# A decoder layer on one core: V as the stationary operand of P times V on column halves, retention sums from high and low parts, and a pair's exponentials ahead of its copies on ScalarE

## The chip, the cores and the metric

One core of one Trainium2 chip runs the whole program in one launch. The metric is the device time of that launch in microseconds (us); the kernel before took 610.33 us (median of 3 runs, 609.69 to 611.58).

## The reference

The input x is 8 batches of 256 tokens of width 128. Three blocks follow, each ahead of a residual add: causal attention with 16 heads of width 64 and a sigmoid gate per token and head; a retention layer (16 heads of width 8, keys and values from ctx, decay mask); and a mixture of 12 experts of which each token takes 3.

```python
sim = einsum('bhid,bhjd->bhij', q, k) * SCALE              # 16 heads of 64, causal
out = sigmoid(x @ Wg) * einsum('bhij,bhjd->bhid', softmax(sim), v)
x = x + out @ Wout
scores = einsum('bhsd,bhtd->bhst', xpos(q), xpos(k)) * D   # retention, 16 heads of 8
x = x + einsum('bhst,bhtd->bhsd', scores, ctx heads)
x = x + sum over the top 3 experts of cw * (gelu(x @ Wup + bup) @ Wdown + bdown)
```

## The kernel before

The instruction streams of the five engines are written out by hand and meet only through semaphores; each engine runs its own stream in order. A batch is two tiles of 128 tokens (T = 2), its heads are taken in 8 pairs, and a batch is 8 **steps** (s = 0 to 7), one pair a step. In a step of TensorE (`step`, L845) stand, in this order: the scores of pair s (`scores`: two mask matmuls, L710, that open the PSUM banks, then L716), the projection of Q and K of pair s+1 (`qk_of`, L676), the turn of the probabilities of pair s-1 (`turn`, L729, six transposes), the product with V of pair s-2 (`weigh`, L742) and the turn of the scaled result of pair s-3 (`o_turn`, L754). The mask matmul that opens a step marks its start in the trace; below, T3 is the start of step 3.

The other blocks are laid into the steps of the next batch. With `prev` the batch before: its last pairs are weighed in steps 0 and 1, its output projection (`project`, L803) runs in step 2 and the start of step 3, the retention sums (`state`, L816 and L817) in steps 4 and 5, the logits of the experts in step 7. With `older`: the counting of slots in steps 0 and 1. So seven times over the work of one batch overlaps with that of the one before it, each time 48.5 us apart; after the last batch the rest of it runs alone (the tail). Then the expert tiles run, and at the end the results are gathered.

VectorE's step (L1158): the row maxima of pair s (`maxima`, L1034 and L1035); then, by step, `choose`, `route_b`, a retention read-out (`read_state`, L1091), the second residual (L1099 and what follows), or `deviation` (an inverse square root of 12 small instructions, L971 to L976, each waiting for the one before it) with the logits' scaling (`route_a`, L1111); then `normalise` of pair s-2 (L1048 to L1050); then the copies of V, the first residual (L1076), the other read-out. ScalarE's step: the copy of Q and K of pair s+1 (L534), the copies of the turned probabilities of pair s-1 (L548), the four exponentials of pair s (L541, L542), the copy of the turned result of pair s-3 (L553). The softmax sums come from a column of ones beside V, so V has 65 columns per head.

GpSimd runs per batch: `queries` (rotation, L406 to L411), `retained` (sums over the products, L434 to L438), `keep` (L473), `pack` (L454), `outer` for the next batch (rotation of the keys, then the outer products `kv`, L423, 2 x 128x1024), `dispatch` (six indirect DMAs, L465). PE's `gates` in step 0 waits for `route_a`'s first instruction (v_lg), because both use the PSUM bank xb.

The instructions that the change touches hang together by these waits:

```python
def scores(b, s): wait(pe, a_P, at(b, PAIRS, s - 1)) ...      # L703: exponentials of s-2 done
def turn(b, s):   pe.wait_ge(a_P, s + 1); wait(pe, a_PT, s)   # L722, L724
def gates(...):   pe.wait_ge(v_lg, at(older, 1, 1))           # L765
def state(b,0,0): pe.wait_ge(v_x1, ...); pe.wait_ge(p_kv, ...)# L811, L812
```

Of the kernel before, what the change touches and what calls it, by code (L numbers as in the profile page):

```python
# [21 lines left out]
VW = DH + 1  # L22
# [57 lines left out]
def decoder(nc, x, ctx, norm_w, wq, wkv, wout, wg, f_wg, f_wup, f_bup, f_wdown, f_bdown, tables, out):  # L80
    with ExitStack() as stack:
# [35 lines left out]
        ones = sb("ones", [P, P])  # L117
        st6 = sb("st6", [P, NT, 6])
# [10 lines left out]
        v_sb = sb("v_sb", [P, T, H, VW])  # L129
        nmx = sb("nmx", [P, 2, 2, 2])  # L130
        p_sb = sb("p_sb", [P, 2, 2, BLOCKS * P])
        pT = sb("pT", [P, 2, 2, BLOCKS * P])
        rr = sb("rr", [P, T, 2])
        rg = sb("rg", [P, T, 2])
        o_sb = sb("o_sb", [P, 2, T, P])
# [16 lines left out]
        kv = sb("kv", [P, T, 2, HALF])  # L152
# [51 lines left out]
        wup_hi = sb("wup_hi", [P, 2, HID], F32R)  # L204
        wup_lo = sb("wup_lo", [P, 2, HID], F32R)
# [28 lines left out]
        def score_place(w, h):  # L234
# [15 lines left out]
        pe_S, pe_T, pe_PV, pe_OT, pe_Z, pe_XT, pe_G, pe_V, pe_OUT, pe_RET, pe_XN, pe_LG = (  # L250
            sem(n) for n in ("pe_S", "pe_T", "pe_PV", "pe_OT", "pe_Z", "pe_XT", "pe_G", "pe_V", "pe_OUT",
                             "pe_RET", "pe_XN", "pe_LG"))
        v_nm, v_split, v_xlo, v_norm, v_V, v_x1, v_x2, v_xn2, v_ret, v_xc3, v_xn3, v_lg, v_dl, v_xrn, v_chain = (
            sem(n) for n in ("v_nm", "v_split", "v_xlo", "v_norm", "v_V", "v_x1", "v_x2", "v_xn2", "v_ret", "v_xc3", "v_xn3",
                             "v_lg", "v_dl", "v_xrn", "v_chain"))
        a_P, a_PA, a_qk, a_hi_wv, a_PT, a_oT, a_V, a_xT, a_xN, a_ge, a_xn3T, a_el = (
            sem(n) for n in ("a_P", "a_PA", "a_qk", "a_hi_wv", "a_PT", "a_oT", "a_V", "a_xT", "a_xN", "a_ge", "a_xn3T", "a_el"))
        p_kv, p_q, p_sum, p_ret, p_pack, p_keep, p_cell, p_chain = (
            sem(n) for n in ("p_kv", "p_q", "p_sum", "p_ret", "p_pack", "p_keep", "p_cell", "p_chain"))
# [101 lines left out]
        def _(pool):  # L361
# [63 lines left out]

            def retained(b):
# [48 lines left out]
            outer(0)  # L475
            with pool.Fori(0, B - 1) as i:
# [30 lines left out]
        def _(act):  # L507
# [28 lines left out]
            def probs(b, s):  # L536
                act.wait_ge(v_nm, at(b, PAIRS, s + 1))
                w = s % 2
                for h in (1, 0):
                    k, n = score_bank(w, h), score_place(w, h)  # L540
                    act.activation(p_sb[:, w, h, 0:P], sc[:, k, S:S + P], ACT.Exp, bias=nmx[:, w, 0, n:n + 1])  # L541
                    act.activation(p_sb[:, w, h, P:3 * P], sc[:, k, 0:S], ACT.Exp,  # L542
                                   bias=nmx[:, w, 1, n:n + 1]).then_inc(a_PA if h else a_P, 1)

            def pT_out(b, s):
                act.wait_ge(pe_T, at(b, PAIRS, s + 1))
                for h in range(2):
                    ins = act.activation(pT[:, s % 2, h, :], tb[h][:, 0:BLOCKS * P], ACT.Copy)  # L548
                ins.then_inc(a_PT, 1)

            def oT_out(b, s):
                act.wait_ge(pe_OT, at(b, PAIRS, s + 1))
                act.activation(oT[:, s, :, :].rearrange("p t i -> p (t i)"), zb[:, 0:S], ACT.Copy).then_inc(a_oT, 1)  # L553

            def v_out(b, n, src, t, half):
                act.wait_ge(pe_V, at(b, 4, n))
                act.activation(v_sb[:, t, half * 8:half * 8 + 8, 0:DH], src[:, :].rearrange("p (h d) -> p h d", h=8), ACT.Copy).then_inc(a_V, 1)

            def step(cur, prev, nxt, s):
# [7 lines left out]
                if (w := lagged(cur, prev, s, 1)) and (cur is not None or s < 1):  # L567
                    pT_out(*w)
# [7 lines left out]
                if (w := lagged(cur, prev, s, 3)) and (cur is not None or s < 3):  # L576
                    oT_out(*w)
# [6 lines left out]
                if prev is not None:  # L584
                    if s == 7:
# [77 lines left out]
        def _(pe):  # L663
# [15 lines left out]
            def qk_of(b, s, turned, nxt):  # L679

                wait(pe, a_oT, turned)
# [18 lines left out]
            def scores(b, s):  # L700
# [3 lines left out]
                if b == 0 and s == 0:  # L704
                    pe.wait_ge(consts, 5)
                    pe.wait_ge(consts_v, 5)
# [13 lines left out]
            def turn(b, s):  # L720
# [6 lines left out]
                for h in range(2):  # L727
                    for k in range(BLOCKS):
                        ins = pe.transpose(tb[h][:, k * P:(k + 1) * P], p_sb[:, s % 2, h, k * P:(k + 1) * P], ident[:, :])  # L729
                ins.then_inc(pe_T, 1)  # L730

            def weigh(b, s):
# [5 lines left out]
                for h in range(2):  # L738
                    for qt_, blocks in ((0, (0,)), (1, (1, 2))):
                        for n, k in enumerate(blocks):  # L740
                            c = (qt_ * 2 + h) * VW
                            ins = pe.matmul(ob[:, c:c + VW], pT[:, s % 2, h, k * P:(k + 1) * P],  # L742
                                            v_sb[:, n, 2 * s + h, :], start=(n == 0), stop=(n == len(blocks) - 1))
                ins.then_inc(pe_PV, 1)

            def o_turn(b, s, qk_out_of, nxt):
                pe.wait_ge(v_norm, at(b, PAIRS, s + 1))

                wait(pe, a_qk, qk_out_of)
                wait(pe, a_oT, at(b, PAIRS, s))  # L750
                if nxt is not None:
                    x_T(nxt)
                for t in range(T):
# [581 lines left out]
```

## Time and profile before

| what | value |
|---|---|
| median of 3 runs | 610.33 us |
| the profiled execution itself | 611.33 us, its span 609.6 us |
| PE busy | 519.3 us (85%), 3969 matmuls |
| DVE busy | 371.3 us (61%), 1286 instructions |
| ACT busy | 301.5 us (49%) |
| POOL busy | 272.0 us (45%) |
| mean granted TensorE clock | 0.934 |
| chain that ended last | PE 47%, issue 20%, POOL 20%, DVE 7% |
| the eight batches with their tail, expert tiles, gathering | 0 to 456 us, to 584 us, to 609.6 us |

Busy shares are taken over the whole span, although its stages differ: from 53 to 391 us the same 48.5 us repeat seven times, and there a row of a 20 us window says more than the page. In a timeline a row "x12" is twelve instructions on end and its time reaches from the first start to the last end; since a matmul's end lies some 0.2 us after the next one's start, the cost of a group is read from its start to the start of the group behind it. An f32 matmul appears as two instructions, an fp32r matmul as one. 1.00 of the granted clock is 2.4 GHz, 0.50 is 1.2 GHz.

### The profile page before, as it was taken

The page shows a single profiled execution, that of the slowest core. Times are in us where ns is not written, and L with a number is a line of the kernel's source. Part 1 is how long each engine was busy: PE and PEld are TensorE (multiplying, and loading weights), DVE is VectorE, ACT ScalarE, POOL GpSimd, SP SyncE. Part 2 cuts the span into 40 slices and gives each one's busy share as a digit, 9 for nine tenths or more (in the row PEclk, how much of TensorE's full clock was granted, in tenths as well). Part 3 has the DMA queues.
Part 4 walks back from the last instruction along what each step waited for, and adds up shares of the span by engine and source line. Part 5 has one row for each costly group of instructions (what it writes and reads, how often), then busy time and mean ns, then how long its engine had stood idle before and what let it go on. Part 6 is the DMA issues. An engine that isn't in the chain of part 4 may idle for free.

```text
span 609.6 us, 13322 instructions
## 1 busy us (share of the span) xinstructions
PE 519.3 (85%) x3969; PEld 449.4 (74%) x3969; DVE 371.3 (61%) x1286; ACT 301.5 (49%) x773; POOL 272.0 (45%) x404
## 2 busy tenths in 40 slices
PE   2899999999999999999999999866119999999910
PEld 1788878878877887887886887751009999999910
DVE  4843377677767757757757756753715465555418
ACT  4566456546645554644744645500007666666600
POOL 3400041842652554355264183184413777777730
PEclk9989999999999999999999999975658999999975
DMA  8000000000000000010010000039168888998335
GB/s 261 10 2 0 2 1 2 26 9 0 17 17 0 4 30 0 0 35 0 0 35 0 2 31 4 2 75 142 28 160 229 251 229 256 238 247 221 111 108 168
DMA packets 69418, 44.99 MB, mean 74 GB/s; under 512 B 10915, under 2 KB 62679, under 8 KB 69392
## 3 DMA queue, kind: packets, MB, share of 16 engines
q1 hardware_dynamic: 54704, 35.23, 22.8%
q0 software_dynamic: 3888, 6.47, 3.2%
q10 hardware_dynamic: 10800, 2.97, 2.4%
q8 instruction: 13, 0.21, 0.1%
q14 instruction: 13, 0.11, 0.1%
HBM read 33.89 MB, written 12.24 MB: 76 GB/s over the span
## 4 chain that ended last, share of the span: by engine, by line
PE 47%; issue 20%; POOL 20%; DVE 7%; DMA 3%; ACT 1%; SPq 1%; POOLq 0%; DVEq 0%; ACTq 0%
POOL tokens_by_expert L465 8%; PE ob L742 6%; PE ob L934 5%; PE zb L934 5%; POOL kv L423 5%; PE sc L676 4%; PE xb L817 4%; PE sc L716 4%; PE zb L676 4%; PE xb L816 3%; POOL kq L408 3%; DVE x_all L1308 2%; PE tb_a L676 2%; PE tb_b L676 2%; POOL kq L406 2%
## 5 line engine op out<-in xcount | busy, mean ns | idle before, releaser
L534 ACT ACTIVATE qk<-zb 128x512 f32<-128x512 f32 x64 | 38.3, 598 | 123.6 <-PE zb L676 123.6
L742 PE MATMUL ob<-v_sb,pT 128*128 128x65 f32 x768 | 95.3, 275 | 1.7 <-DVE o_sb L1050 1.7
L497 POOL DMA_INDIRECT results_by_token<-y_sb,row_i x72 | 82.8, 1150 | 29.2 <-issue 28.9
L742 PEld LDWEIGHTS ob<-v_sb,pT 128*128 128x128 f32 x768 | 92.6, 195 | 1.9 <-issue 1.9
L446 POOL TENSOR_TENSOR spare_p<-tri 128x1 f32<-128x1 f32 x60 | 11.5, 192 | 117.1 <-DVE xn L1106 84.8
L542 ACT ACTIVATE p_sb<-sc,nmx 128x256 f32<-128x256 f32 x128 | 63.5, 496 | 0.0
L716 PE MATMUL sc<-qk 64*128 64x256 f32 (+1 forms) x512 | 59.8, 353 | 0.2 <-ACT qk L534 0.2
L716 PEld LDWEIGHTS sc<-qk 64*128 64x128 f32 x512 | 44.5, 188 | 14.7 <-issue 8.5
L1048 DVE RECIPROCAL rr<-ob 128x4 f32<-128x4 f32 x64 | 11.5, 179 | 68.7 <-PE ob L742 68.7
L465 POOL DMA_INDIRECT tokens_by_expert<-packed,slot_i x48 | 47.2, 983 | 13.7 <-issue 12.8
L636 ACT ACTIVATE wup_hi<-wup_sb 128x512 fp32r<-128x512 f32 x36 | 22.8, 633 | 57.4 <-issue 35.3
L541 ACT ACTIVATE p_sb<-sc,nmx 128x128 f32<-128x128 f32 x128 | 48.8, 381 | 1.0 <-DVE nmx L1035 1.0
L817 PE MATMUL xb<-kv,tri 128*128 128x512 f32 x64 | 37.1, 663 | 12.4 <-DVE prod L1091 11.9
L406 POOL TENSOR_TENSOR kq<-xn,tab 128x256 f32<-128x256 f32 x8 | 5.9, 733 | 87.0 <-DVE xn L1066 87.0
L434 POOL TENSOR_TENSOR sum<-prod 128x256 f32<-128x256 f32 x32 | 23.3, 727 | 47.7 <-DVE prod L1091 47.7
L1035 DVE TENSOR_REDUCE nmx<-sc 128x2 f32<-128x512 f32 x64 | 43.6, 681 | 0.0
L676 PE MATMUL zb<-xT_hi,wqk_hi 128*128 128x256 f32 x112 | 41.8, 373 | 0.0
L553 ACT ACTIVATE oT<-zb 128x256 f32<-128x256 f32 x64 | 26.6, 415 | 28.4 <-PE zb L754 28.4
L1091 DVE TENSOR_TENSOR prod<-xb,qt 128x512 f32<-128x512 f32 x32 | 22.1, 690 | 29.7 <-POOL qt L411 15.7
L1034 DVE TENSOR_REDUCE nmx<-sc 128x2 f32<-128x256 f32 x64 | 27.1, 424 | 20.4 <-PE sc L716 16.6
L934 PE MATMUL ob<-wdn_sb,hT 128*128 128x128 f32 x288 | 35.1, 275 | 0.0
L934 PE MATMUL zb<-wdn_sb,hT 128*128 128x128 f32 x288 | 35.1, 275 | 0.0
(235 smaller groups left out, 1407.6 us busy)
## 6 DMA issues: line engine op xcount, KB each, us to landing
wup_sb<-in_L_ffn_Wup SPq DMA_DIRECT2D x36, 256.0 KB
wdn_sb<-in_L_ffn_Wdown SPq DMA_DIRECT2D x36, 256.0 KB
xg<-tokens_by_expert SPq DMA_DIRECT2D x36, 129.0 KB
tokens_by_expert<-padding SPq DMA_DIRECT2D x12, 258.0 KB, 7.3
bdn_now<-in_L_ffn_bdown ACTq DMA_DIRECT2D x36, 64.0 KB
results_by_token<-y_sb,row_i POOLq DMA_INDIRECT x72
wkv_sb<-in_L_attn_Wkv SPq DMA_DIRECT2D x2, 512.0 KB, 6.2
ctx_b<-in_ctx SPq DMA_DIRECT2D x8, 128.0 KB, 2.1
```

What stands on the lines that cost most here:

```text
L423: ins = pool.tensor_tensor(o, bc(k, 3, RD), bc(v, 2, RD), ALU.mult)
L465: pool.indirect_dma_start(out=xs, out_offset=bass.IndirectOffsetOnAxis(ap=slot_i[:, t, k:k + 1], axis=0), in_=packed[:, t, k, :], in_offse ...
L497: pool.indirect_dma_start(out=ys, out_offset=bass.IndirectOffsetOnAxis(ap=row_i[:, u, a:a + 1], axis=0), in_=y_sb[:, u, a, :], in_offset=None,
L534: act.activation(qk[:, :, :].rearrange("p h j -> p (h j)"), zb[:, :], ACT.Copy).then_inc(a_qk, 1)
L541: act.activation(p_sb[:, w, h, 0:P], sc[:, k, S:S + P], ACT.Exp, bias=nmx[:, w, 0, n:n + 1])
L542: act.activation(p_sb[:, w, h, P:3 * P], sc[:, k, 0:S], ACT.Exp, bias=nmx[:, w, 1, n:n + 1]).then_inc(a_PA if h else a_P, 1)
L676: ins = pe.matmul(o, lhs[l], rhs[m], start=(n == 0), stop=(last and n == 2), skip_group_check=True)
L716: ins = pe.matmul(sc[:, score_bank(w, h), o:o + n], qk[r, 0, t * P:(t + 1) * P], qk[r, 1, 0:n], start=False, stop=(t == 0), skip_group_che ...
L742: ins = pe.matmul(ob[:, c:c + VW], pT[:, s % 2, h, k * P:(k + 1) * P], v_sb[:, n, 2 * s + h, :], start=(n == 0), stop=(n == len(blocks) - 1))
L817: pe.matmul(xb[:, :], tri[:, :], kv[:, t, half, :], start=(t == 0), stop=True).then_inc(pe_RET, 1)
L934: ins = pe.matmul((zb, ob)[u % 2][:, a * D:(a + 1) * D], hT[:, u % 2, n, a * P:(a + 1) * P], wdn_sb[:, u, n, :], start=(n == 0), stop=(n = ...
L1035: dve.tensor_reduce(nmx[:, w, 1, :], sc[:, w:w + 2, 0:S], AX.X, ALU.max, negate=True).then_inc(v_nm, 1)
```

## The change

The product with V: V (64 columns of a head) is the stationary operand, and the turned probabilities stream through it; the two heads of a pair write to the lower and the upper 64 partitions of one bank, so the result comes out already turned. The turn of the result, its copy on ScalarE and the column of ones go. The softmax sums come from the exponentials (accum_out). The factor gate/sum is spread to 128x256 on VectorE (`ratio`), turned on TensorE at the end of `turn`, copied by ScalarE beside the probabilities (the copies are 512 wide instead of 384), and VectorE scales the result with it from PSUM into oT (`scale_out`). `ratio` of pair s-1 stands at the head of VectorE's step, before the maxima.

The retention sums: kv is split into a high part (ScalarE, `outer_high`, two 128x1024 copies in step 2) and a low part (GpSimd, `outer_low`, two 128x1024 subtractions after `dispatch`); each f32 matmul of `state` becomes two fp32r matmuls. kv lies where wkv was, and the experts' split weights lie in kv_lo. On GpSimd `outer` for the next batch stands before `pack`.

ScalarE: the exponentials of pair s come before the copies of the turned probabilities of pair s-1. The output projection runs in one piece in step 2.

```diff
             def outer_low(b):
+                pool.wait_ge(a_kv, at(b, 1, 1))
+                for t in range(T):
+                    ins = pool.tensor_tensor(kv_lo[:, t, :, :], kv[:, t, :, :], kv_hi[:, t, :, :], ALU.subtract)
+                ins.then_inc(p_lo, 1)
...
                 keep((i, 0))
+                outer((i, 1))
                 pack((i, 0))
-                outer((i, 1))
                 dispatch((i, 0))
+                outer_low((i, 1))
...
             def probs(b, s):
-                    act.activation(p_sb[:, w, h, 0:P], sc[:, k, S:S + P], ACT.Exp, bias=nmx[:, w, 0, n:n + 1])
+                    act.activation(p_sb[:, w, h, 0:P], sc[:, k, S:S + P], ACT.Exp, bias=nmx[:, w, 0, n:n + 1],
+                                   accum_out=total[:, w, 0, h:h + 1])
...
             def pT_out(b, s):
+                wait(act, v_norm, at(b, PAIRS, s - 1))
-                    ins = act.activation(pT[:, s % 2, h, :], tb[h][:, 0:BLOCKS * P], ACT.Copy)
+                    ins = act.activation(pT[:, s % 2, h, :], tb[h][:, :], ACT.Copy)
-            def oT_out(b, s):
...
+            def outer_high(b):
+                act.wait_ge(p_kv, at(b, 1, 1))
+                for t in range(T):
+                    ins = act.activation(kv_hi[:, t, :, :], kv[:, t, :, :], ACT.Copy)
+                ins.then_inc(a_kv, 1)
...
-                if (w := lagged(cur, prev, s, 1)) and (cur is not None or s < 1):
-                    pT_out(*w)
...
                     probs(cur, s)
-                if (w := lagged(cur, prev, s, 3)) and (cur is not None or s < 3):
-                    oT_out(*w)
+                if (w := lagged(cur, prev, s, 1)) and (cur is not None or s < 1):
+                    pT_out(*w)
...
             def turn(b, s):
+                pe.wait_ge(v_rg, at(b, PAIRS, s + 1))
+                for t in range(T):
+                    ins = pe.transpose(tb[t][:, BLOCKS * P:], rg[:, s % 2, t, :], ident[:, :])
...
             def weigh(b, s):
-                for h in range(2):
-                    for qt_, blocks in ((0, (0,)), (1, (1, 2))):
-                        for n, k in enumerate(blocks):
-                            c = (qt_ * 2 + h) * VW
-                            ins = pe.matmul(ob[:, c:c + VW], pT[:, s % 2, h, k * P:(k + 1) * P],
-                                            v_sb[:, n, 2 * s + h, :], start=(n == 0), stop=(n == len(blocks) - 1))
+                for t in range(T):
+                    for h in range(2):
+                        ins = pe.matmul(ob[h * DH:(h + 1) * DH, t * P:S], v_sb[:, t, 2 * s + h, :],
+                                        pT[:, s % 2, h, t * S:(2 + t) * P], start=(t == 0), stop=(t == 1), skip_group_check=True)
-            def o_turn(b, s, qk_out_of, nxt):
...
             def state(b, t, half):
-                    pe.wait_ge(p_kv, at(b, 1, 1))
+                    pe.wait_ge(p_lo, at(b, 1, 1))
                 if t:
-                    pe.matmul(xb[:, :], ones[:, :], kv[:, 0, half, :], start=True, stop=False)
-                pe.matmul(xb[:, :], tri[:, :], kv[:, t, half, :], start=(t == 0), stop=True).then_inc(pe_RET, 1)
+                    pe.matmul(xb[:, :], ones_r[:, :], kv_hi[:, 0, half, :], start=True, stop=False)
+                    pe.matmul(xb[:, :], ones_r[:, :], kv_lo[:, 0, half, :], start=False, stop=False)
+                pe.matmul(xb[:, :], tri_r[:, :], kv_hi[:, t, half, :], start=(t == 0), stop=False)
+                pe.matmul(xb[:, :], tri_r[:, :], kv_lo[:, t, half, :], start=False, stop=True).then_inc(pe_RET, 1)
...
-            def normalise(b, s, link):
...
+            def ratio(b, s, link):
...
+                dve.wait_ge(a_P, at(b, PAIRS, s + 1))
+                link(dve.reciprocal(rr[:, :, :], total[:, s % 2, :, :]))
+                dve.tensor_tensor(rg[:, s % 2, :, :].rearrange("p t (h d) -> p t h d", h=2), bc(rr[:, :, :], 3, DH),
+                                  bc(gate[:, :, 2 * s:2 * s + 2], 3, DH), ALU.mult).then_inc(v_rg, 1)
+
+            def scale_out(b, s):
+                dve.wait_ge(pe_PV, at(b, PAIRS, s + 1))
+                dve.tensor_tensor(oT[:, s, :, :], ob[:, 0:S].rearrange("p (t i) -> p t i", t=T),
+                                  pT[:, s % 2, :, BLOCKS * P:], ALU.mult).then_inc(v_norm, 1)
...
             def step(cur, prev, nxt, older, s, link):
+                if (w := lagged(cur, prev, s, 1)) and (cur is not None or s < 1):
+                    ratio(*w, link)
                 if cur is not None:
                     maxima(cur, s)
...
-                    normalise(*w, link)
+                    scale_out(*w)
```

## Rows read from the trace of the kernel before

**Rows 1.** Windows view, one steady stretch: busy of PE, PEld, DVE, ACT, POOL; granted clock

```profile
240.00:260.00 20.00, 19.37 (x156) 16.67 (x155) 16.39 (x62) 13.64 (x39) 7.51 (x11) 1.00 0.00 0
```

**Rows 2.** TensorE's timeline, 235 to 279 us: start, duration, engine, line, operation, tiles, shape, count

```profile
235.70 1.02 PE L816 MATMUL xb<-kv,ones 128*128 128x512 f32 x2
236.56 1.02 PE L817 MATMUL xb<-kv,tri 128*128 128x512 f32 x2
237.42 0.38 PE L710 MATMUL sc<-mask,ident 128*128 128x256 bf16 x2
...
251.71 0.40 PE L710 MATMUL sc<-mask,ident 128*128 128x256 bf16 x2
252.04 0.92 PE L716 MATMUL sc<-qk 64*128 64x256 f32 x8
252.89 0.38 PE L676 MATMUL zb<-xT_hi,wqk_hi 128*128 128x256 f32 x1
...
254.36 1.45 PE L742 MATMUL ob<-v_sb,pT 128*128 128x65 f32 x12
255.64 0.39 PE L754 MATMUL zb<-ident,o_sb 128*128 128x128 f32 x2
256.55 0.50 PE L676 MATMUL xb<-wv_hi,xT_hi 128*128 128x512 f32 x1 [0.52 <-DVE filled L1140]
...
259.42 0.39 PE L710 MATMUL sc<-mask,ident 128*128 128x256 bf16 x2
...
266.71 0.38 PE L710 MATMUL sc<-mask,ident 128*128 128x256 bf16 x2
...
278.33 0.38 PE L710 MATMUL sc<-mask,ident 128*128 128x256 bf16 x2
```

**Rows 3.** Lines view, one copy of ScalarE: busy us, mean ns, idle before

```profile
L534 ACT ACTIVATE qk<-zb 128x512 f32<-128x512 f32 x64 | 38.3, 598 | 123.6 <-PE zb L676 123.6
```

**Rows 4.** VectorE's timeline, 240 to 257 us, same columns as Rows 2

```profile
240.00 0.62 DVE L1099 SCALAR_TENSOR_TENSOR x2b<-ret,brs,x1b 128x128 f32<-128x128 f32 x2 [0.28 <-POOL ret L438]
...
243.93 0.16 DVE L1071 TENSOR_SCALAR brs<-bmv 128x2 f32<-128x2 f32 x1
...
246.30 0.18 DVE L1111 TENSOR_TENSOR lg<-xb,brs 128x24 f32<-128x24 f32 x1
...
248.16 0.42 DVE L1034 TENSOR_REDUCE nmx<-sc 128x2 f32<-128x256 f32 x1 [0.35 <-PE sc L716]
...
249.72 0.18 DVE L1126 TENSOR_SCALAR hit<-rep 128x24 bf16<-128x24 f32 x1
...
251.68 0.16 DVE L1049 TENSOR_TENSOR rg<-rr,gate 128x4 f32<-128x4 f32 x1
251.88 0.42 DVE L1050 TENSOR_TENSOR o_sb<-ob,rg 128x256 f32<-128x256 f32 x1
...
256.63 1.81 DVE L1049 TENSOR_TENSOR rg<-rr,gate 128x4 f32<-128x4 f32 x1
```

**Rows 5.** GpSimd's timeline, 240 to 261 us, same columns as Rows 2

```profile
240.83 0.40 POOL L473 COPY x_all<-x2b 128x256 f32 x1
...
253.91 0.72 POOL L406 TENSOR_TENSOR kq<-ctx_b,tab 128x256 f32<-128x256 f32 x1
...
256.46 3.87 POOL L423 TENSOR_TENSOR kv<-kt,ctx_b 128x1024 f32<-128x1024 f32 x2
```

**Rows 6.** Windows view of the first batch: PE busy, granted clock

```profile
28.00:30.00 2.00, 0.81 (x7) 1.00 0.00 0
30.00:32.00 2.00, 2.00 (x15) 0.64 0.00 0
```

**Rows 7.** GpSimd's timeline in the tail, same columns as Rows 2

```profile
403.90 1.03 POOL L465 DMA_INDIRECT tokens_by_expert<-packed,slot_i  x1
...
411.30 0.74 POOL L406 TENSOR_TENSOR kq<-xn,tab 128x256 f32<-128x256 f32 x1
```

**Rows 8.** TensorE's timeline in the tail, same columns as Rows 2

```profile
422.10 2.08 PE L816 MATMUL xb<-kv,ones 128*128 128x512 f32 x2 [0.84 <-DVE prod L1091]
```

More of the change, by code:

```diff
@@ L21 @@
 PAIRS = H // 2
-VW = DH + 1
 BLOCKS = 3
@@ L475, in _ @@
             outer(0)
+            outer_low(0)
             with pool.Fori(0, B - 1) as i:
@@ L584, in step @@
                 if prev is not None:
+                    if s == 2:
+                        outer_high(prev)
                     if s == 7:
@@ L677, in split_product, with qk_of @@
                 return ins
-            def qk_of(b, s, turned, nxt):
-                wait(pe, a_oT, turned)
+            def qk_of(b, s, nxt):
                 if s == 0:
@@ L782, in values @@
                         pe.wait_ge(a_qk, at(b, PAIRS, 3))
-                        if prev is not None:
-                            pe.wait_ge(a_oT, at(prev, PAIRS, 7))
                     if n == 2:
@@ L788, in values, with project @@
                     split_product(dst[:, :], (xT_hi[:, c], xT_lo[:, c]), (wv_hi[:, k], wv_lo[:, k]), True).then_inc(pe_V, 1)
-            def project(cur, b, pairs):
+            def project(cur, b):
                 pe.wait_ge(a_bup, 1)
@@ L799, in project @@
                     pe.wait_ge(v_filled, at(b, 1, 1))
-                pe.wait_ge(a_oT, at(b, PAIRS, pairs[-1] + 1))
+                pe.wait_ge(v_norm, at(b, PAIRS, PAIRS))
                 for t in range(T):
-                    for s in pairs:
+                    for s in range(PAIRS):
                         ins = pe.matmul(xb[:, t * P:(t + 1) * P], oT[:, s, t, :], wout_sb[:, s, :],
@@ L850, in step @@
                 if prev is not None:
-                    if s == 3:
-                        project(cur, prev, [PAIRS - 1]).then_inc(pe_OUT, 1)
                     if s in (4, 5):
                         state(prev, s - 4, 0)
-                done = at(prev, PAIRS, PAIRS + s - 3) if s < 4 and prev is not None else at(cur, PAIRS, s - 3) if cur is not None else 0
-                z_seen = 0 if prev is None else at(prev, PAIRS, PAIRS)
                 if cur is not None and s + 1 < PAIRS:
-                    qk_of(cur, s + 1, done, nxt)
-                    z_seen = at(cur, PAIRS, s + 2)
-                elif cur is not None:
-                    z_seen = at(cur, PAIRS, PAIRS)
-                    if nxt is not None:
-                        qk_of(nxt, 0, done, None)
-                        z_seen = at(nxt, PAIRS, 1)
+                    qk_of(cur, s + 1, nxt)
+                elif cur is not None and nxt is not None:
+                    qk_of(nxt, 0, None)
                 if cur is not None and s == 0:
@@ L872, in step @@
                 if prev is not None and s == 2:
-                    project(cur, prev, list(range(PAIRS - 1)))
+                    project(cur, prev).then_inc(pe_OUT, 1)
                 if prev is not None and s == 7:
@@ L877, in step @@
                     weigh(*w)
-                if (w := lagged(cur, prev, s, 3)) and (cur is not None or s < 3):
-                    o_turn(*w, z_seen, nxt if s == 3 else None)
+                if s == 3 and nxt is not None:
+                    pe.wait_ge(a_qk, at(cur, PAIRS, s + 2))
+                    x_T(nxt)
                 if cur is not None:
@@ L964, in _ @@
             dve.memset(ones16[:, :], 1.0).then_inc(consts_v, 1)
+            dve.wait_ge(consts_v, 1)
+            dve.tensor_copy(ones_r[:, :], ones[:, :]).then_inc(consts_v, 1)
+            dve.wait_ge(consts, 5)
+            dve.tensor_copy(tri_r[:, :], tri[:, :]).then_inc(consts_v, 1)
             dve.wait_ge(tables_ready, 7)
```

64 lines of the change are left out of this document (26 added, 38 removed).

## The prediction

> **What bounds the kernel now.** Read the window view first: in the stretch that repeats seven times TensorE is busy 19.4 of 20 us at granted clock 1.00, VectorE 16.4, ScalarE 13.6, GpSimd 7.5 [rows 1]. So TensorE is the bound and VectorE is not far behind. Then TensorE's timeline by the mask matmuls that open the steps: T6 at 237.42, T1 at 251.71, T3 at 266.71, T5 at 278.33 [rows 2]. With the period of 48.5 us the loop has four segments: T1 to T3 15.0, T3 to T5 11.6, T5 to T6 7.6, T6 to T1 14.3. I forecast each, because what one engine gives up counts only where that engine sets the segment's length.
>
> **The product with V.** Before, its 12 passes take 255.64 - 254.36 = 1.28 us, 0.107 each [rows 2]. After, there are four f32 matmuls, two of 256 and two of 128 columns, in two passes each. The trace doesn't show column halves. From below: an f32 pass of 512 columns takes 0.43 (0.86 from 235.70 to 236.56 for two [rows 2]), so the eight passes are 1.28 end to end and 0.64 if the halves run side by side. From above: 1.28 plus what the scores pay for entering and leaving a split array. The nearest row is L716: the same eight passes with the same columns, on two row halves, between unsplit neighbours, take 252.89 - 252.04 = 0.85 [rows 2], 0.21 over 0.64; hence 1.49 at most. I take 0.85: 0.43 less per step, 3.4 per loop if TensorE is the bound.
>
> The Trainium skill (TensorE: Matmul & The Clock Gate, Part 3: Packing small matmuls) says that a weight load overlaps running matmuls only where the row groups differ, and column halves share them. By that rule, as an estimate, eight loads of 64 columns (half of the 0.107 that a pass with 128 columns of weights takes at most [rows 2]) stand in the open: 0.43 on 0.64, 1.07, half of the gain. No row here has column halves; it is part of the third rival.
>
> The two turns of the result go and two of the factor come: nothing on TensorE, but these now wait for VectorE.
>
> **The retention sums.** One f32 matmul of 512 columns costs 0.86. Twelve fp32r matmuls of 512 columns run from 256.55 to 259.42 [rows 2], 0.24 each; two are 0.48, so 0.38 less, six times per loop: 2.3. From both sides: 0.86 (nothing gained) to 0.43. With the product that is 5.7 off TensorE; alone it would make the loop 42.8.
>
> **ScalarE.** The copy of the result (128x256) goes; two copies grow from 384 to 512 columns, the size that takes 598 ns [rows 3]; the two high parts are about 1.0 each by that row. The sums beside the exponentials are not in the trace: from nothing to one small instruction each, as VectorE's 0.16 for 128x4 [rows 4], 0.64 per step; I take nothing, as 6 of 20 us are free [rows 1]. Without that cover it would be up to 0.64 in the one or two steps where VectorE waits for the exponentials at once: at most 1.3 per loop. Exponentials first: the copies of the turned pair now end the step, and the next turn needs them 2.6 us into its own step, so they stay hidden.
>
> **GpSimd.** The low parts are two subtractions of 128x1024, 1.94 each by the outer products (3.87 for two [rows 5]), up to 2.9 by the 0.72 of 128x256. Dispatch ahead of them takes 411.30 - 403.90 = 7.4 [rows 7]. By the order of the code the slots are ready about 8.5 us behind T1 (one read-out behind the values of step 1), so the low parts end near T1 + 19.8, which is T3 + 5.2. The first sum asks for them at T3 + 5.1, the rotation of the queries behind them in GpSimd's queue gets its input at T3 + 6: hidden, but without slack. At 2.9 each they cost about 1 us per loop.
>
> **VectorE and the moved outer products.** The scaling triple becomes one instruction behind the product and two (0.55 by [rows 4], one now 128x256) at the head of the next step. The row that decides: the factor instruction of L1049, two operands in SBUF, takes 0.16 at 251.68 and 1.81 at 256.63 [rows 4]; the latter ends at 258.44, when the first of GpSimd's two outer products (256.46 + 1.94 = 258.40 [rows 5]) ends. VectorE is held until GpSimd's instruction is done. In the change `outer` starts behind `keep`, which ends 1.2 us after the residual's start (240.83 + 0.40 against 240.00 [rows 4, 5]); kv starts 2.55 later (253.91 to 256.46 [rows 5]). So with x the start of L1099, kv runs from x + 3.8 to x + 7.7. VectorE reaches the inverse square root of step 7 at 243.93 now, with `ratio` added and a wait of 0.35 gone at about x + 3.8; it is 12 linked instructions in 2.37 us (243.93 to 246.30 [rows 4]), most with two operands in SBUF. Two or three get through between GpSimd's instructions, the rest (1.9) runs after x + 7.7: it ends near x + 9.9, not x + 6.2. That is 3.7 us, and TensorE's `gates` in step 0 wait for the instruction behind it.
>
> **The sum by segments.** T1 to T3, TensorE's own: two products less (-0.86), four passes of `project` more (+0.43): 14.6. T3 to T5, a chain from the product of step 3 over scaling, first residual, queries and read-out to the second sum of step 4: the four passes moved away (-0.43), product (-0.43), two small VectorE instructions (2 x 0.20 [rows 4]), the sum itself (-0.38), two factor turns before the product (+0.21), one collision with the rotation (+0.35): 10.5. T5 to T6: two pairs of sums (-1.5), product (-0.43), and a new wait: the factor's turn stands behind step 4's inverse square root, which VectorE has ended with `ratio` at about T5 + 4.6, while TensorE gets there at T5 + 3.6; with the second sum's wait +1.3: 7.0. T6 to T1: the residual starts at T6 + 3.1 (2.6 now, plus `ratio` in front), x + 9.9 as above, then 3.6 to T1 (rest of the routing 0.7, scaling 0.34, `ratio` 0.55, maxima to hits 1.7 from 248.16 to 249.72 and its 0.18 [rows 4], counts 0.3): 16.6. Without the hold it would be 13.1, TensorE's own work there. Together 48.7: +0.2 per loop, +1.4 in seven. What TensorE gives up comes back as a wait for VectorE.
>
> Outside the loop: six products of the first batch, 6 x 0.43 = 2.6 less. In the tail TensorE is at half clock (2.08 for two f32 passes [rows 8], 1.02 at full [rows 2]); three sums on the chain, with two, four and four passes, 8.5 us, get half as long; 0.7 of that lies behind an inverse square root: -3.5. GpSimd's chain there loses `outer` (6.4) and gains the low parts (3.9), but the slots become its bound: between 0 and -2.5, taken as -1.7. Sum: 611.3 + 1.4 - 2.6 - 5.2 = 604.9; the median of the runs is 1.0 under the profiled execution: **604 us**.
>
> **Rivals.** First, the hold does not bite: VectorE's chain slips past the outer products, or these find other work. T6 to T1 is 13.1, the loop 45.2; 604 - 24.5 = **580 us**. For it: TensorE's 19.4 of 20. Against it: 1.81 beside 0.16, and that kv falls right on the linked chain. Chance 0.26.
>
> Second, slower: TensorE's clock. TensorE would now stand still some 3 us before the gates and 1 to 1.6 us in steps 4 and 5. In the first batch, two microseconds in which it was busy 0.81 were followed by two at a granted clock of 0.64 [rows 6]; at half clock passes take twice as long [rows 8]. If the clock falls in every loop, the dense work behind each wait costs 1 to 2 us more: with two falls +2 per loop, 604 + 14 = **618 us**. It decides from 0.9 us per loop (6.3 in seven). Against it: part of that work waits for VectorE anyway. Chance 0.26.
>
> Third, the column halves don't run side by side: with 1.28 to 1.49 the four products outside T6 to T1 lose 1.7 to 2.6 per loop and the first batch its gain: about **620 us**. Chance 0.12. By the rule of the Trainium skill above it would be half of that, about 612.
>
> **How the numbers follow.** The forecast has 0.36. Its own range is 597 to 611. Between 578 and 624 lie all cases but their edges; the low parts at 2.9 (+7) and the sums beside the exponentials (+9) are inside. A change under 0.3% (608.5 to 612.2) can hardly be told from none. Faster: nearly all of the first rival, 0.32 of the forecast's 0.36, a little of the others: 0.61. Same 0.10, slower 0.29.
>
> **What would show it.** In the profile after: the product's group 0.85 from start to start and two rows of 64 columns overlapping; sums of 0.48 per former f32 matmul; ScalarE's exponentials no longer than before. The chain: in step 7, small VectorE instructions of 1 to 2 us beside kv, and TensorE idle before L769's successor, released by VectorE's logit scaling; TensorE's busy share in a 20 us window near 17.5, the loop still near 48.5. A loop of 45 with VectorE unheld would prove the first rival; half-clock windows inside the loop the second; product groups of 1.3 the third. The forecast's mechanism is wrong if the loop shrinks by more than 2 us while VectorE's instructions are held, or if the wait before the gates is under 1 us.

## The result, and the profile after

The changed kernel takes 642.61 us (median, 638.78 to 643.85) beside 610.12 for the kernel before: ratio 1.0528, 95% interval 1.0507 to 1.0548. The forecast was 604, so sign and size are wrong. The profiled execution spans 642.5 us (609.6 before). By the masks that open it, step 5 of the second batch is at 86.51 (84.33 before), of the eighth at 407.79 (374.92); from there to the end both take 234.7. Of the 32.9 us, 2.2 come before the loop, 30.7 in it (six periods, 53.5 on the mean against 48.4), nothing behind it.

First the page of the kernel after: engines' busy time, then TensorE's granted clock in 40 slices.

```profile
PE 503.1 (78%) x3713; PEld 409.0 (64%) x3713; DVE 426.2 (66%) x1287; ACT 331.5 (52%) x981; POOL 314.1 (49%) x420
PEclk9899999979979898887988979976557999999975
```

VectorE is busy 426 us where it was 371 before, with one instruction more (1287, 1286): some of them last longer. The timeline of the kernel after, steps 5 to 7 and 0 (columns: start, length, engine, line, operation, tiles, shapes, count, idle time ahead and what ended it), put in order of engine:

```profile
254.41 0.50 PE L818 MATMUL xb<-kv_hi,ones_r 128*128 128x512 f32 x1 [0.29 <-DVE prod L1094]
255.44 0.39 PE L724 MATMUL sc<-mask,ident 128*128 128x256 bf16 x2
258.40 0.87 PE L757 MATMUL ob<-pT,v_sb 128*64 128x256 f32 x8
259.21 0.43 PE L724 MATMUL sc<-mask,ident 128*128 128x256 bf16 x2
268.40 0.62 PE L773 MATMUL xb<-wg_sb,xN 128*128 128x16 f32 x4 [2.53 <-DVE lg L1114]
272.12 0.59 PE L724 MATMUL sc<-mask,ident 128*128 128x256 bf16 x2
...
258.27 0.60 DVE L1102 SCALAR_TENSOR_TENSOR x2b<-ret,brs,x1b 128x128 f32<-128x128 f32 x2
262.45 1.79 DVE L1074 TENSOR_SCALAR brs<-bmv 128x2 f32<-128x2 f32 x1
264.28 1.88 DVE L971 TENSOR_SCALAR nwt<-brs 128x2 int32<-128x2 int32 x1
266.19 0.17 DVE L972 TENSOR_SCALAR nwy<-nwt 128x2 int32<-128x2 int32 x1
268.16 0.18 DVE L1114 TENSOR_TENSOR lg<-xb,brs 128x24 f32<-128x24 f32 x1
...
262.27 3.87 POOL L425 TENSOR_TENSOR wkv_sb<-kt,ctx_b 128x1024 f32<-128x1024 f32 x2
```

The product with V takes 259.21 - 258.40 = 0.81 (1.28 in [rows 2]); the four fp32r passes of two former sums take 255.44 - 254.41 = 1.03, 0.52 per sum (0.86 in [rows 2]). And the hold in step 7 is there as forecast: two instructions on 128x2 last 1.79 and 1.88 beside GpSimd's outer products, the logit scaling comes 268.16 - 258.27 = 9.9 after the residual, and the gates wait 2.53 for it.

Then step 3, the same view:

```profile
288.07 0.39 PE L724 MATMUL sc<-mask,ident 128*128 128x256 bf16 x2
290.39 0.49 PE L743 MATMUL tb_b<-ident,p_sb 128*128 128x128 f32 x3
294.74 0.48 PE L746 MATMUL tb_a<-ident,rg 128*128 128x128 f32 x1 [3.85 <-DVE rg L1048]
295.36 1.55 PE L757 MATMUL ob<-pT,v_sb 128*64 128x256 f32 x8
...
288.58 5.56 DVE L1027 TENSOR_SCALAR xrn<-x_all,mv,rs 128x128 f32 x2
294.06 0.16 DVE L1047 RECIPROCAL rr<-total 128x4 f32<-128x4 f32 x1
294.26 0.43 DVE L1048 TENSOR_TENSOR rg<-rr,gate 128x256 f32<-128x256 f32 x1
...
289.37 4.68 POOL L432 TENSOR_TENSOR kv_lo<-wkv_sb,kv_hi 128x1024 fp32r<-128x1024 f32 x2
```

The two instructions that make the next batch's `xrn` (`norm_in`, 0.34 us each elsewhere) start just before GpSimd's low parts, and the second ends with them, 5.56 after the first one's start. All 16 of the run (shortest, middle and longest in ns):

```profile
L1027 DVE TENSOR_SCALAR xrn<-x_all,mv,rs x16: 339/348/5336, 8.6 to 342.6; 128x128 f32 x12, 128x128 f32<-128x128 f32 x4
```

In five batches the first of the two takes 0.35 us and the second 5.28 to 5.34, through both low parts; in the batch ahead of these they take 1.96 and 2.38. The factor of the next pair stands behind them, and TensorE waits 3.85 us for it. The product that follows lasts 1.55 from its first start to its last end, where it lasted 0.87 in step 6. The clock, by windows of 5 us (length, busy time of each engine, then the granted clock, DMA share, GB/s):

```profile
265.00:270.00 5.00, 2.32 (x17) 1.89 (x18) 4.45 (x19) 1.37 (x5) 1.14 (x1) 0.96 0.09 26
270.00:275.00 5.00, 5.00 (x28) 3.15 (x29) 3.99 (x19) 2.74 (x11) 1.35 (x3) 0.50 0.00 0
290.00:295.00 5.00, 1.15 (x9) 0.91 (x9) 4.97 (x5) 0.60 (x1) 4.04 (x2) 0.85 0.02 5
295.00:300.00 5.00, 5.00 (x23) 3.06 (x23) 3.51 (x13) 3.42 (x12) 0.89 (x2) 0.50 0.00 0
```

Behind each of the two waits (TensorE busy 2.32 and 1.15 of 5 us) the clock is at 0.50, the lower level of 1.2 GHz, for 5 us or more, and TensorE busy throughout. One period in segments, with what the forecast gave, and the same in experiments told below:

| us | before | forecast | after | norm_in early | outer back | both | low on VectorE |
|---|---|---|---|---|---|---|---|
| T6 to T1 | 14.3 | 16.6 | 16.7 | 17.3 | 12.7 | 12.7 | 12.7 |
| T1 to T3 | 15.0 | 14.6 | 16.0 | 16.0 | 15.5 | 16.3 | 15.5 |
| T3 to T5 | 11.6 | 10.5 | 15.4 | 10.3 | 15.4 | 10.3 | 10.3 |
| T5 to T6 | 7.6 | 7.0 | 7.1 | 7.1 | 7.1 | 7.1 | 7.1 |

(After, the period from 255.44 on. The five periods of the changed kernel that prepare a next batch take 53.6 to 55.1, the sixth 50.2. T1 to T3 is 16.0 in the period shown, where the half clock lasts into it, and 14.4 to 14.6 in four of the six.) The 4.9 of T3 to T5 is the step that failed. The trace has a control of its own: the last batch has no next one and so no `norm_in`, and there T3 to T5 takes 10.5, the forecast's number (in the kernel before, that segment is 11.5 in the last batch and 11.6 in the others).

### The profile page after: what moved, and what is told of

Read it like the earlier page. It is cut to its first block, busy times and chain, and to the rows that moved or that the text cites. A ratio compares the mean times of both kernels' runs of the same rounds, so it can differ in the third digit from the quotient of the medians.

```text
span 642.5 us, 12929 instructions
## 1 busy us (share of the span) xinstructions
PE 503.1 (78%) x3713; PEld 409.0 (64%) x3713; DVE 426.2 (66%) x1287; ACT 331.5 (52%) x981; POOL 314.1 (49%) x420
## 4 chain that ended last, share of the span: by engine, by line
PE 34%; DVE 27%; issue 22%; POOL 8%; DMA 5%; SPq 3%; DVEq 0%; ACT 0%; POOLq 0%; ACTq 0%
PE ob L931 4%; PE zb L931 4%; PE ob L757 3%; PE xb L805 3%; DVE nwt L971 3%; PE sc L691 3%; DVE nmx L1035 2%; POOL tokens_by_expert L474 2%; DVE brs L1074 2%; DMA xg<-tokens_by_expert 2%; DVE x_all L1313 2%; PE zb L691 2%; PE sc L730 2%; PE tb_a L691 2%; PE tb_b L691 2%
## 5 line engine op out<-in xcount | busy, mean ns | idle before, releaser
L1053 DVE TENSOR_TENSOR oT<-ob,pT 128x256 f32<-128x256 f32 x64 | 27.0, 421 | 60.0 <-PE ob L757 60.0
L730 PE MATMUL sc<-qk 64*128 64x256 f32 (+1 forms) x512 | 66.1, 381 | 0.2 <-ACT qk L545 0.2
L757 PE MATMUL ob<-pT,v_sb 128*64 128x256 f32 (+1 forms) x512 | 64.4, 379 | 0.5 <-DVE oT L1053 0.5
L432 POOL TENSOR_TENSOR kv_lo<-wkv_sb,kv_hi 128x1024 fp32r<-128x1024 f32 x16 | 37.4, 2362 | 48.5 <-ACT kv_hi L571 48.4
L651 ACT ACTIVATE kv_lo<-wup_sb 128x512 fp32r<-128x512 f32 x36 | 22.8, 633 | 56.8 <-issue 29.6
L757 PEld LDWEIGHTS ob<-pT,v_sb 128*64 128x64 f32 x512 | 34.8, 152 | 23.8 <-issue 15.4
L746 PE MATMUL tb_a<-ident,rg 128*128 128x128 f32 x64 | 20.4, 319 | 32.8 <-DVE rg L1048 32.4
L561 ACT ACTIVATE pT<-tb_a 128x512 f32<-128x512 f32 x64 | 39.2, 612 | 1.4 <-PE tb_b L746 1.4
L561 ACT ACTIVATE pT<-tb_b 128x512 f32<-128x512 f32 x64 | 39.8, 622 | 0.0
L1048 DVE TENSOR_TENSOR rg<-rr,gate 128x256 f32<-128x256 f32 x64 | 35.9, 561 | 2.2
```

The costliest lines, as they stand in the source:

```text
L432: ins = pool.tensor_tensor(kv_lo[:, t, :, :], kv[:, t, :, :], kv_hi[:, t, :, :], ALU.subtract)
L561: ins = act.activation(pT[:, s % 2, h, :], tb[h][:, :], ACT.Copy)
L730: ins = pe.matmul(sc[:, score_bank(w, h), o:o + n], qk[r, 0, t * P:(t + 1) * P], qk[r, 1, 0:n], start=False, stop=(t == 0), skip_group_che ...
L757: ins = pe.matmul(ob[h * DH:(h + 1) * DH, t * P:S], v_sb[:, t, 2 * s + h, :], pT[:, s % 2, h, t * S:(2 + t) * P], start=(t == 0), stop=(t ...
```

## Experiments

Theory A: GpSimd's long instructions hold VectorE's in two places, step 3 (low parts on `norm_in`) and step 7 (outer products on the inverse square root). Its main rival is the forecast's second one: TensorE's clock.

**1. `norm_in` ahead of step 2.**

```diff
                 for s in range(2, PAIRS):
-                    step(cur, prev, nxt, None, s, link)
                     if s == 2 and nxt is not None:
                         norm_in(nxt)
+                    step(cur, prev, nxt, None, s, link)
```

> The changed kernel with one VectorE group moved: the two tensor_scalars that make the next batch's xrn (norm_in) go ahead of step 2's work and no longer behind it, where GpSimd forms the low parts (2.36 us each). Theory A (VectorE's instructions are held while GpSimd's two-input instructions run, and xrn behind the low parts is what TensorE waits 3.85 us for in step 3): xrn takes about 0.34 us each instead of 2.1 to 2.8, the wait ahead of the turned rg in step 3 falls under 0.5 us, step 3 to step 5 goes from 14.9 to 10.5-11 us, the loop from 54.6 to about 50.4; 7 batches: about 613 us. Theory B (TensorE's half clock is the loss, by other idle time): only the 3.85 us wait or less goes, the half clock after it stays: about 625 us or more. Theory C (step 3 is bound by the low parts themselves through the sums): 635-643 us, a new wait ahead of the first sum.

619.83 us, ratio 1.0162 (1.0134 to 1.0190). Groups of instructions by line, first the kernel after, then this run (busy, mean ns, idle ahead):

```profile
L1027 DVE TENSOR_SCALAR xrn<-x_all,mv,rs 128x128 f32 x12 | 32.2, 2719 | 0.0
L746 PE MATMUL tb_a<-ident,rg 128*128 128x128 f32 x64 | 20.4, 319 | 32.8 <-DVE rg L1048 32.4
```

```profile
L1027 DVE TENSOR_SCALAR xrn<-x_all,mv,rs 128x128 f32 x12 | 3.8, 350 | 4.0 <-DVE w_all L1159 4.0
L746 PE MATMUL tb_a<-ident,rg 128*128 128x128 f32 x64 | 19.3, 301 | 14.7 <-DVE rg L1048 14.5
```

2719 ns on the mean become 350, T3 to T5 becomes 10.3, near the forecast's 10.5. Theory A holds for step 3, and the loop is 50.3 where it expected 50.4; the time is 7 us above its number, as that took 54.6 for each of seven periods, where six have a mean of 53.5. Some 0.8 us come back in step 2 (8.2 instead of 7.4), where `norm_in` now stands ahead of `ratio`.

**2. Outer product behind `pack` again, and 3. both edits.**

```diff
-                outer((i, 1))
                 pack((i, 0))
+                outer((i, 1))
                 dispatch((i, 0))
```

> The changed kernel with GpSimd's outer product put back behind pack, its place of before; all else as changed. Theory A (the outer product holds VectorE's deviation of step 7, and the gates wait behind it): the 2.53 us wait ahead of the gates and the half clock after it go, step 6 to step 1 goes from 16.7 to about 13 us, the loop from 54.6 to about 50.9, about 616 us. Theory B (the place of the outer product does not matter, the deviation is late by another cause): within 1% of 642. Theory C (behind pack it delays dispatch and the low parts and the sums come late): 642 or more, with a wait ahead of the first sum in step 4.

> Both edits together: norm_in ahead of step 2, the outer product behind pack. Theory A (two separate holds): the gains add, loop about 46.5 us, about 586 us, under the 610 of the kernel before. Rival (both holds draw on one slack, so the second gain is eaten by a later resource: low parts and sums late, or exponentials with their 0.2 us reads of the accumulator): 600 to 612.

619.98 us, ratio 1.0177 (1.0157 to 1.0196), and with both 596.19, 0.9804 (0.9765 to 0.9843). The same groups, after and with the outer product back:

```profile
L971 DVE TENSOR_SCALAR nwt<-brs 128x2 int32<-128x2 int32 x16 | 18.9, 1181 | 0.6
L773 PE MATMUL xb<-wg_sb,xN 128*128 128x16 f32 x32 | 5.1, 272 | 15.2 <-DVE lg L1114 15.2
```

```profile
L971 DVE TENSOR_SCALAR nwt<-brs 128x2 int32<-128x2 int32 x16 | 6.8, 424 | 0.6
L773 PE MATMUL xb<-wg_sb,xN 128*128 128x16 f32 x32 | 4.5, 254 | 0.0
```

The gates no longer wait and T6 to T1 is 12.7. The gains of the edits, 3.7 and 3.5% of the time before, add to 7.2%: two separate holds. The loop with both is 46.4, as expected; 596 instead of 586 us, as the expectation took 54.6 for every period of the changed kernel, where the mean is 53.5: six periods give 43, the stretches ahead and behind 2 each.

One collision stays, or comes back, with the outer product behind `pack`. T1 to T3 is 15.5, where the forecast had 14.6: the rotation and the outer products again stand beside the routing in step 1, the instruction for `slot` takes 0.67 instead of the changed kernel's 0.18, and TensorE waits for what follows (experiment 2; 0.52 in [rows 2]):

```profile
212.60 0.50 PE L691 MATMUL xb<-wv_hi,xT_hi 128*128 128x512 f32 x1 [1.06 <-DVE filled L1143]
```

**4. Without the high and low parts.** The sums in one fp32 pass, outer product behind `pack`; product with V and exponentials as changed.

```diff
...
-                pe.matmul(xb[:, :], tri_r[:, :], kv_hi[:, t, half, :], start=(t == 0), stop=False)
-                pe.matmul(xb[:, :], tri_r[:, :], kv_lo[:, t, half, :], start=False, stop=True).then_inc(pe_RET, 1)
+                pe.matmul(xb[:, :], tri[:, :], kv[:, t, half, :], start=(t == 0), stop=True).then_inc(pe_RET, 1)
```

> The changed kernel without the retention's high and low parts: the sums are again one fp32 pass, the outer product stands behind pack, nothing is computed by the ScalarE copy or the GpSimd subtraction. The product with V on column halves and the order of the exponentials stay. Theory A (all of the loss is from the split and the moved outer product): about 8 x 3.5 us below the kernel before, some 582 us, without a half-clock stretch that the kernel before lacks. Rival (the new product with V, the accumulator reads or the order on ScalarE cost as much as they give): 605 to 620.

596.24 us, ratio 0.9799 (0.9772 to 0.9827); loop 46.7. The product with V and the new order give 2%, half of what theory A had put on them; with the holds cleared the split adds nothing to that (experiment 3), with them it costs 46 us.

**5. `norm_in` between step 2's maxima and its `scale_out`** (outer product back).

```diff
                     maxima(cur, s)
+                    if s == 2 and nxt is not None:
+                        norm_in(nxt)
...
                     step(cur, prev, nxt, None, s, link)
-                    if s == 2 and nxt is not None:
-                        norm_in(nxt)
```

> The run with both edits, but norm_in stands between step 2's maxima and its scale_out, where VectorE waits 3.98 us for the product with V, and no longer ahead of the ratios. In the run with both, TensorE waits 1.01 us for rg in step 2 (0.20 without norm_in ahead of it). Theory: that wait falls to 0.2, step 2 to 3 goes from 8.6 to 7.8 us, the loop from 46.4 to 45.6, 595 to about 589 us. Rival (step 2's end is set by the exponentials or by the low parts, which then run beside norm_in again): 594 to 600, with xrn over 1 us.

593.79 us, ratio 0.9735 (0.9685 to 0.9784), loop 45.9. The wait in step 2 is 0.19 and the direction right, the gain smaller than expected: T3 to T5 gives 0.3 back, where TensorE waits 0.89 for the low parts.

**6. The order of the exponentials undone** (on experiment 5).

```diff
+                if (w := lagged(cur, prev, s, 1)) and (cur is not None or s < 1):
+                    pT_out(*w)
                 if cur is not None:
...
                     probs(cur, s)
-                if (w := lagged(cur, prev, s, 1)) and (cur is not None or s < 1):
-                    pT_out(*w)
```

> The run before this one (norm_in mid, outer product behind pack) with ScalarE's order of the kernel before: pT of the last pair first, then the exponentials of this one. pT is used one step later, the exponentials' sums and blocks at the next step's transposes, so theory A (the new order is what gives in the short steps 3, 6 and 7): the exponentials start 0.3 to 1.1 us later in each step, the loop grows by 1 to 3 us, 7 to 20 us in all. Rival (the order has slack either way): within 2 us of the run with norm_in mid.

644.68 us, ratio 1.0492 (1.0435 to 1.0550): 51 us more, both expectations far too low. The timeline of this run shows a cycle across four engines:

```profile
262.46 0.60 ACT L561 ACTIVATE pT<-tb_a 128x512 f32<-128x512 f32 x1 [0.28 <-PE tb_b L746]
264.57 0.50 ACT L554 ACTIVATE p_sb<-sc,nmx 128x256 f32<-128x256 f32 x1
265.19 0.18 DVE L1047 RECIPROCAL rr<-total 128x4 f32<-128x4 f32 x1 [0.71 <-ACT p_sb L554]
265.40 0.42 DVE L1048 TENSOR_TENSOR rg<-rr,gate 128x256 f32<-128x256 f32 x1
267.27 0.27 PE L746 MATMUL tb_b<-ident,rg 128*128 128x128 f32 x1
267.58 0.60 ACT L561 ACTIVATE pT<-tb_a 128x512 f32<-128x512 f32 x1 [0.22 <-PE tb_b L746]
```

The copies of the turned pair wait for the turn of the factor, this for `ratio`, this for the exponentials of the same pair, and those now stand behind the copies of the pair before: 267.58 - 262.46 = 5.1 us from one pair's copies to the next, 4.4 for the same two in experiment 5 (in the first batch, where little else is laid in, 4.9 and 3.8). So the new product needs the new order. But the cycle is not all of the 51 us. In the six periods it makes T6 to T1 16.0 instead of 12.7, some 20 us. Another 13.5 are the low parts' hold again: in three of the six, T3 to T5 takes 15.2 instead of 10.7, because `ratio` of step 3 now falls beside them:

```profile
293.76 5.61 DVE L1048 TENSOR_TENSOR rg<-rr,gate 128x256 f32<-128x256 f32 x1
294.41 4.67 POOL L432 TENSOR_TENSOR kv_lo<-wkv_sb,kv_hi 128x1024 fp32r<-128x1024 f32 x2
```

The rest, T1 to T3 and the stretch ahead of the loop, was not taken apart.

**7. TensorE kept busy in both waits** (on the changed kernel).

```diff
+                if s == 2:
+                    for _ in range(30):
+                        pe.transpose(tb[0][:, BLOCKS * P:], ident[:, :], ident[:, :])
                 pe.wait_ge(v_rg, at(b, PAIRS, s + 1))
```

(and 18 more ahead of the gates)

> The changed kernel with TensorE kept busy in its two long waits: 30 extra transposes of the identity ahead of the wait for rg in step 2's pair (in step 3), 18 ahead of the wait of the gates in step 0, into a place that is written again afterwards. The holds stay; only the clock is to change. Theory A (holds first, and the half clock behind each wait adds to them): the granted clock stays near 1.0 after the two waits, the instructions after them run in half the time, 2 to 4 us per loop come back, 615 to 630 us. Theory B (the clock is the whole of the loss, rival 2 of the forecast): 600 to 612 us. Theory C (what follows the waits is bound by other engines): about 642 us, or more by the extra work.

636.30 us, ratio 1.0423 (1.0378 to 1.0467). The windows of this run behind the same two waits:

```profile
266.00:271.00 5.00, 4.17 (x36) 2.99 (x37) 4.62 (x24) 3.44 (x13) 0.76 (x3) 1.00 0.00 0
291.00:296.00 5.00, 4.14 (x31) 2.75 (x30) 4.44 (x15) 3.42 (x12) 1.86 (x3) 1.00 0.00 0
```

The clock stays at 1.00 (2.4 GHz), and 6 of the 33 us come back. By the traces the five periods with both waits take 52.4 on the mean instead of 54.2, 1.8 less each; the added transposes cost 2.1 ahead of the loop and 0.9 in the sixth period, where there is no such wait to fill. The forecast's second rival is real, near its price of 2 per loop, and not the main cause: those five periods are 5.7 longer than the 48.5 before. Theory B falls; theory A expected 13 to 28 us, more than came back.

**8. Low parts by a copy with one input** (the sums then take the outer product twice; one small instruction of GpSimd stands ahead of the copies).

```diff
-                    ins = pool.tensor_tensor(kv_lo[:, t, :, :], kv[:, t, :, :], kv_hi[:, t, :, :], ALU.subtract)
+                    ins = pool.tensor_copy(kv_lo[:, t, :, :], kv[:, t, :, :])
```

> The changed kernel with the low parts formed by a copy that reads one tensor where the subtraction reads two (the sums then take the outer product twice over: that part of the arithmetic is changed; time only). Theory A (what holds VectorE's xrn is a GpSimd instruction with two inputs from SBUF): xrn about 0.34 us each beside the copies, the 3.85 us wait ahead of rg under 0.5, about 613 to 621 us as where norm_in was moved. Rival (any GpSimd instruction of that length holds it): xrn as long as a copy lasts, and 630 to 642 us.

617.19 us, ratio 1.0106 (1.0052 to 1.0159). The time falls where theory A put it, and still the mechanism is the rival's; the timeline of this run:

```profile
274.09 3.04 DVE L1028 TENSOR_SCALAR xrn<-x_all,mv,rs 128x128 f32 x2
275.02 2.02 POOL L433 CAST kv_lo<-wkv_sb 128x1024 fp32r<-128x1024 f32 x2
277.67 0.33 PE L747 MATMUL tb_a<-ident,rg 128*128 128x128 f32 x1 [1.27 <-DVE rg L1049]
```

`xrn` ends at 277.13, when the copies end (277.04); again the first of the two takes 0.35, the second 2.76. GpSimd instructions with one input hold it too, until they end; the run is faster because the copies last 1.04 each and not 2.36. On VectorE's side the forecast looked for two operands in SBUF ([rows 4]), and that was too narrow: `brs` and `nwt`, held in step 7, read one tensor. The Trainium skill (SBUF — State Buffer, section Who interferes with whom) says that a VectorE copy, cast or tensor_scalar can, under conditions on its operands, take the port pair that VectorE shares with GpSimd, and that whoever issues first has the pair for its whole instruction while the other is fully blocked. The ends here (277.13 and 277.04) agree. Who came first these records do not tell: the held `xrn` is put at 274.37, ahead of the first copy at 275.02.

**9. Low parts on VectorE, in the 4 us of step 2 in which it waits** (on experiment 5; `outer_low` is now two `dve.tensor_tensor`, placed behind `norm_in`, and ScalarE forms the high parts at the head of step 2).

```diff
+                if prev is not None and s == 2:
+                    outer_low(prev)
...
-                outer_low((i, 1))
```

> From the run with norm_in mid and the outer product behind pack: the low parts are subtracted on VectorE, in step 2 between the maxima and norm_in, where it waits 3.98 us for the product with V; ScalarE forms the high parts at the head of step 2 and no longer at its end. GpSimd is free of them. Theory A (GpSimd's queue, dispatch and then low parts, delays the first sum in each loop by some 0.9 us and in the drained last batch by the low parts' 4.6): the subtractions take about 1.1 us each on VectorE by the 0.42 of 128x256, the wait ahead of the first sum goes, loop 45.9 to about 45, drain 4 to 5 us shorter, 593.8 to about 583. Rival (VectorE is now the late one in steps 2 and 3, or the early high parts delay the copy of q and k): the wait before rg or the scores grows, 590 to 600.

586.49 us, ratio 0.9628 (0.9597 to 0.9659): the fastest version, 3.7% under the kernel before. First its timeline, then two rows of experiment 5 for comparison:

```profile
251.58 2.36 DVE L1025 TENSOR_TENSOR kv_lo<-wkv_sb,kv_hi 128x1024 fp32r<-128x1024 f32 x2
388.99 0.80 PE L811 MATMUL xb<-kv_hi,tri_r 128*128 128x512 f32 x1 [3.98 <-DVE x1b L1076]
```

```profile
393.62 4.64 POOL L432 TENSOR_TENSOR kv_lo<-wkv_sb,kv_hi 128x1024 fp32r<-128x1024 f32 x2
398.40 0.77 PE L820 MATMUL xb<-kv_hi,tri_r 128*128 128x512 f32 x1 [14.53 <-POOL kv_lo L432]
```

In the drained last batch the first sum waited 14.53 us for low parts that GpSimd formed behind the dispatch; now it waits 3.98 for the residual. From the last step 5 to the end it takes 228.4 us, 233.7 in experiment 5. Theory A was right but for the loop, 45.6 and not 45. Against experiment 4 the split now gives some 10 us. The subtractions are not free for GpSimd either: the instruction of its dispatch that stands beside them lasts 3.21 us, 0.97 in the middle of all 48, and this in five batches:

```profile
251.56 3.21 POOL L467 DMA_INDIRECT tokens_by_expert<-packed,slot_i  x1 [0.30 <-issue]
```

**10. The exponentials first, alone, on the kernel before.**

```diff
-                if (w := lagged(cur, prev, s, 1)) and (cur is not None or s < 1):
-                    pT_out(*w)
                 if cur is not None:
...
                     probs(cur, s)
+                if (w := lagged(cur, prev, s, 1)) and (cur is not None or s < 1):
+                    pT_out(*w)
```

> The kernel before with one part of the change alone: ScalarE does a pair's exponentials first and the copies of the turned pair after. Theory (the order pays for the ratio that stands ahead of the transposes in the changed kernel, and gives nothing of its own where there is no ratio): within 0.5% of the kernel before. Rival (the cycle from the exponentials over the transposes and their copy to the next exponentials also bounds the short steps of the kernel before, 4.15 and 4.81 us long): 1 to 2 us less per loop, 597 to 604 us.

605.27 us, ratio 0.9937 (0.9915 to 0.9959), loop 47.84 instead of 48.50: between the two, a small gain of its own.

## Why the prediction was wrong

- **The product with V: right.** 0.81 at full clock, forecast 0.85, bounds 0.64 to 1.49. The trace has the matmuls of the two halves start in pairs, 0.01 us apart: they run side by side, and the third rival is out. By the rule of the Trainium skill weighed there (TensorE: Matmul & The Clock Gate, Part 3: Packing small matmuls) the estimate was 1.07; this trace does not agree with it.
- **The sums: right**, 0.52 per former f32 matmul, forecast 0.48.
- **ScalarE: nearly.** Each exponential with a sum is followed by an instruction of its own that reads it (0.2 us in the record). A pair's four go from 1.22 to 1.6 us from start to start, 0.39 more per step, inside the bound of 0.64. The high parts match (1.08 each). That the new order is a condition and not only hidden (experiment 6) the forecast didn't see.
- **Step 7: right.** Forecast for the logit scaling x + 9.9, measured 9.9; T6 to T1 16.6 from 3.1 + 9.9 + 3.6, measured 16.7 from 2.8 + 9.9 + 4.0; T5 to T6 7.0, measured 7.1. Experiment 2 shows the cause by taking it away: 12.7, where the forecast had 13.1 without the hold.
- **T3 to T5 is the step that failed**: its 10.5 left out `norm_in`. The text asked of the low parts only whether they come in time ("hidden, but without slack"), not whom they hold meanwhile, though in the next paragraph it uses that rule for the outer products. It even had their place: its T3 + 5.2 for their end, less 2 x 1.94, is T3 + 1.3, and they start at 289.37, T3 + 1.3. VectorE reaches `norm_in` at 288.58, and `ratio`, which the change put on the path to TensorE, stands behind. Measured 15.4; 10.3 with the hold gone (experiment 1). The low parts took 2.36 each where 1.94 was taken and 2.9 was the bound.
- **The clock (second rival)** came on top, at some 1.8 us in a period with both waits (experiment 7; 2 was its price), not in place of the holds.
- **Outside the loop: wrong in two terms.** The first batch gave nothing: step 3 of the second comes at 72.73 (72.71 before), and its hold then costs 2.2 (forecast -2.6 in all). The trace after shows where the products' gain went: step 1 of the first batch takes 10.9 instead of 6.5, with two new waits, for the factor and for the copies of the turned pair, which now stand behind the exponentials (in experiment 10, with the new order alone, it takes 9.2). In the drain the read-outs are 3.6 shorter, as forecast (-3.5), but the first of them comes 3.6 later, counted from the last step 5, where 1.7 earlier was forecast: the low parts stand behind the dispatch of [rows 7] on GpSimd, as experiment 9 shows by taking them away, and the last step 7 is held as the others.

```profile
22.61 0.33 PE L746 MATMUL tb_a<-ident,rg 128*128 128x128 f32 x1 [1.33 <-DVE rg L1048]
26.27 0.50 PE L691 MATMUL tb_a<-wv_hi,xT_hi 128*128 128x512 f32 x1 [1.85 <-ACT pT L561]
447.55 0.77 PE L820 MATMUL xb<-kv_hi,tri_r 128*128 128x512 f32 x1 [6.61 <-POOL kv_lo L432]
```

In spans: 609.6 + 1.4 - 2.6 - 5.2 = 603.2 was forecast and 642.5 measured. Of the 39.3 between, 4.8 lie ahead of the loop (2.2 + 2.6), 29.5 in six periods (30.7 - 1.2; 25 of them in T3 to T5), 5.0 behind it (5.2 less 0.2 of the seventh period). The first rival, VectorE unheld at a loop of 45.2 and 580 us, is nearly what experiment 9 reaches (45.5 on the mean, 586 us) once these two holds are gone.

## What to carry to other kernels

When work moves to GpSimd, list for its whole duration which VectorE instructions from SBUF to SBUF the order of the code puts beside it, in every step, and what stands behind them; a wait that is met in time says nothing of that. A vector engine that gets onto TensorE's path (here by a factor that is turned with the pair) makes each of its stalls TensorE's. Here, two subtractions of 2.4 us in all were better on an engine that idles for a known 4 us than on a free engine that holds another.

## What the runs showed of the hardware

- Held VectorE instructions were `TENSOR_SCALAR` on 128x128 (up to 5.34 us instead of 0.34, through two GpSimd instructions on end; the 2.72 of the groups view is a mean of held ones and free ones) and on 128x2 (1.8 instead of 0.16), and `TENSOR_TENSOR` on 128x256 (5.61 instead of 0.43, experiment 6). They stood beside GpSimd instructions with two inputs, `xrn` in experiment 8 beside ones with one; copies from PSUM were not held (0.69 for each `v_sb` beside the outer products of the run with both edits, as without them).
- It also goes the other way: an indirect DMA instruction of GpSimd lasted 3.21 us beside VectorE's two subtractions of 1.22 each, instead of 0.97 (experiment 9). That the subtractions are the cause was not tried further.
- Eight fp32 passes with 64-column weights on alternating column halves took 0.81 us, 0.10 each, against 0.107 each for the twelve full-width ones before, though each streamed two to four times the columns.
- ScalarE's sum beside an activation costs about 0.1 us more per activation, as a second instruction.
